# Selective scan: 512 columns of the second input product move from VectorE to GpSimd

### Which function is being tuned?

```
a       = -exp(A_log)                                    # channel x state
decay_n = exp(dt * a[:, n])                              # channel x position
fed_n   = (dt * x) * B[n]                                # B[n]: one value for each position
state_n[t] = decay_n[t] * state_n[t-1] + fed_n[t]        # each sequence starts from zero
y      += state_n * C[n]                                 # summed over the 16 states
```

### Which lines change?

GpSimd makes a second product in each step, columns 0 to 511 of the second half of the channels, once the second scan of the step before is over. VectorE makes columns 512 to 1023. A new semaphore, `fed_first_ready`, tells VectorE that GpSimd's part is there; the second scan waits for it.

```diff
@@ gpsimd
                         pool.wait_ge(s.state_ready.sem, s.state_ready.at(n * 2 + -2))
                         nc.gpsimd.tensor_tensor(fed[:, 0, :], dtx[:, 0, :], b_all[:, r, :], ALU.mult).then_inc(s.input_ready.up(trips), 1)
 
+                        pool.wait_ge(s.state_ready.sem, s.state_ready.at(n * 2 + -1))
+                        nc.gpsimd.tensor_tensor(fed[:, 1, :512], dtx[:, 1, :512], b_all[:, r, :512], ALU.mult).then_inc(s.fed_first_ready.up(trips), 1)
+
@@ vector
                         dve.wait_ge(s.state_ready.sem, s.state_ready.at(n * 2 + -1))
-                        nc.vector.tensor_tensor(fed[:, 1, :], dtx[:, 1, :], b_all[:, r, :], ALU.mult).then_inc(s.fed_ready.up(trips), 1)
+                        nc.vector.tensor_tensor(fed[:, 1, 512:], dtx[:, 1, 512:], b_all[:, r, 512:], ALU.mult).then_inc(s.fed_ready.up(trips), 1)
                         for c in range(DC):
                             dve.wait_ge(s.decay_ready.sem, s.decay_ready.at(n * 2 + c))
                             if c == 0:
                                 dve.wait_ge(s.input_ready.sem, s.input_ready.at(n))
                             else:
                                 dve.wait_ge(s.fed_ready.sem, s.fed_ready.at(n))
+                                dve.wait_ge(s.fed_first_ready.sem, s.fed_first_ready.at(n))
 
```

More of the change, by code:

```diff
@@ L299 @@
     "sums_ready", "sums_used", "wq_ready", "wT_psum", "wT_ready", "spread_ready",
-    "masked_ready", "limits_ready", "limitsT_psum", "limitsT_ready", "exponents_ready", "values_spread",
+    "masked_ready", "fed_first_ready", "limits_ready", "limitsT_psum", "limitsT_ready", "exponents_ready", "values_spread",
     "read_psum", "read_copied", "read_turned", "mask_ready", "seeded", "oT_rest_ready", "onward_ready",
```

### What does the profiler show before the change?

The page is one execution under the profiler, slowest core; times in us unless marked ns, Lnnn a source line. Parts: engine busy times, 40 slices in busy tenths (PEclk is TensorE's granted clock), DMA queues, the critical chain, the costliest instruction groups (busy, mean ns, idle before and its releaser), DMA issues. The chain is left out here.

```text
span 1809.8 us, 30480 instructions
## 1 busy us (share of the span) xinstructions
PE 1535.3 (85%) x11168; PEld 1117.0 (62%) x11168; DVE 1319.2 (73%) x2278; ACT 861.2 (48%) x1354; POOL 462.1 (26%) x531
## 2 busy tenths in 40 slices
PE   6899999999899998457778769989998768989864
PEld 5678888888797566122366534579986335746631
DVE  3289999999775774689888584557777843668687
ACT  3356777666524363544344412445666322526544
POOL 2233444433243341155305101320000000415200
PEclk9999999999999998778898989999999899999875
DMA  4000000001000000100010002010000320010000
GB/s 158 24 21 29 29 29 29 23 20 29 1 13 11 4 3 8 38 0 0 0 50 5 12 20 119 2 42 8 16 18 30 112 77 33 2 63 2 1 1 24
DMA packets 18294, 49.99 MB, mean 28 GB/s; under 512 B 2050, under 2 KB 8578, under 8 KB 17028
## 3 DMA queue, kind: packets, MB, share of 16 engines
q1 hardware_dynamic: 18180, 48.44, 8.0%
HBM read 47.39 MB, written 1.05 MB: 27 GB/s over the span
## 5 line engine op out<-in xcount | busy, mean ns | idle before, releaser
L2277 DVE SCALAR_TENSOR_TENSOR arena<-psum,arena 128x1016 f32<-128x1016 f32 (+2 forms) x240 | 303.5, 1265 | 35.9 <-ACT arena L2214 30.2
L915 DVE TENSOR_REDUCE limits<-psum 128x4 f32<-128x512 f32 (+2 forms) x256 | 148.0, 620 | 78.8 <-PE psum L770 48.7
L2123 PE MATMUL psum<-ssm_XT_hi,ssm_split 128*128 128x512 f32 x640 | 194.5, 406 | 11.8 <-POOL ssm_split L2082 5.7
L883 ACT ACTIVATE PT<-psum 128x1024 f32<-128x1024 f32 x112 | 108.6, 1021 | 105.7 <-PE psum L801 105.7
L2214 ACT ACTIVATE arena<-psum,arena 128x1024 f32<-128x1024 f32 x80 | 89.2, 1115 | 105.9 <-PE psum L2123 104.6
L2123 PEld LDWEIGHTS psum<-ssm_XT_hi,ssm_split 128*128 128x128 f32 x640 | 116.2, 191 | 37.1 <-POOL ssm_split L2082 11.0
L770 PE MATMUL psum<-K,QR 32*128 32x256 f32 (+1 forms) x320 | 112.7, 421 | 6.1 <-DVE limits L915 5.0
L2081 POOL TENSOR_TENSOR ssm_split<-arena,const 128x256 fp32r<-128x256 f32 x80 | 58.5, 731 | 198.9 <-PE psum L2123 196.0
L2123 PE MATMUL psum<-ssm_XT_lo,ssm_split 128*128 128x512 f32 x320 | 101.0, 397 | 0.0
L427 PE MATMUL psum<-const 128*128 128x512 bf16 x262 | 80.7, 421 | 15.1 <-PEq L610 4.1
L2968 POOL TENSOR_TENSOR fed<-dtx,b_all 128x1024 f32<-128x1024 f32 x16 | 67.3, 4208 | 83.6 <-DVE state L3045 51.6
(11 more groups left out here) (486 smaller groups left out, 3737.5 us busy)
## 6 DMA issues: line engine op xcount, KB each, us to landing
expert_mask<-in_expert_masks SPq DMA_DIRECT2D x32, 256.0 KB, 3.0
arena<-in_ssm_in SPq DMA_DIRECT2D x16, 384.0 KB, 3.1
arena<-in_L_xattn SPq DMA_DIRECT2D x1, 5120.0 KB, 16.0
arena<-in_ssm_in SPq DMA_DIRECT2D x16, 256.0 KB, 3.0
arena<-in_L_ffn SPq DMA_DIRECT2D x1, 2592.0 KB, 9.2
arena<-in_L_xattn SPq DMA_DIRECT2D x2, 1280.0 KB, 9.2
arena<-in_L_ffn SPq DMA_DIRECT2D x1, 2176.0 KB, 9.0
ssm_gated<-in_ssm_z SPq DMA_DIRECT2D x4, 512.0 KB, 5.4
```

What stands on the lines that cost most here:

```text
L883: nc.scalar.activation(PT[:, u % 2, 2 * k:2 * k + 2, :, :].rearrange("p r h q -> p (r h q)"), p.psum[:, (2 + 2 * k) * 512:(4 + 2 * k) * 51 ...
L915: ins = nc.vector.tensor_reduce(limits[:, u % 2, r, :, k], score_bank(r)[:, :].rearrange("p (h k) -> p h k", h=4)[:, :, lo:hi], AX.X, ALU. ...
L2123: ins = nc.tensor.matmul(bank[tile_bank(r, tile) + half][:, :], w_part(tile, kw, c), x_part(kx, c, slice(half * 512, (half + 1) * 512)), s ...
L2277: ins = nc.vector.scalar_tensor_tensor(out[:, :, ago:], product[:, :, :P - ago], tap, out[:, :, ago:], ALU.mult, ALU.add)
```

### How long did it take before?

| | before |
|---|---|
| median of 3 runs | 1809.48 us |
| the profiled execution | 1811.62 us |
| its span | 1809.8 us |
| VectorE busy over the span | 1319.2 us (73%) |
| GpSimd busy over the span | 462.1 us (26%) |
| the scan loop's stretch | 771 to 900 us |
| VectorE busy in it | 124.38 of 129 us |
| GpSimd busy in it | 67.33 of 129 us |
| ScalarE busy in it | 51.68 of 129 us |

### What was predicted before the run?

The prediction took the 16-step scan loop to be bound by VectorE: 1.1 us lost, 0.53 won and about 0.1 for handovers make +0.7 us a step, times 16 +11 us, so 1820.5 us, range 1813 to 1830.

### What happened to the run time?

The edit cost 0.73% of the run time.

| | before | after |
|---|---|---|
| median, 6 runs each | 1809.88 us (1808.7 to 1812.43) | 1823.97 us (1818.46 to 1826.06) |
| the profiled execution | 1811.62 us | 1825.33 us |
| its span | 1809.8 us | 1823.3 us |
| VectorE busy over the span | 1319.2 us | 1329.5 us |
| GpSimd busy over the span | 462.1 us | 480.9 us |

The kernel is slower by 14.1 us; the ratio is 1.0073, with a 95% interval of 1.0058 to 1.0088.

A forecast was written before the change was run, and what follows sets the result against it.

The forecast's parts named there:

- no room for the new product: Scan loop: the reads' 2.24 us window, where GpSimd can progress, is already full with its first product.
- the new product has to stand alone: Scan loop: the new 512-column product, about 1.1 us, runs with VectorE blocked or waiting for it at the second scan.
- The sum in the loop: Each of 16 steps loses 1.1 us and wins 0.53 us: +0.6 us a step before handovers.
- the handing over from one engine to the other: Scan loop: two handovers a step cost about 0.1 us, raising the loss to +0.7 us a step.
- The worse course: Scan loop: first scan precedes the new product, GpSimd's next long product delays the second scan; near +1.1 us a step, 1827 us.
- The way to a gain: Scan loop: new product ends within the 7.2 us step, full 8.5 us won, 1801 us; chance of faster 0.12.

The follow-up runs named there:

- a second comparison: The changed kernel measured once more, unaltered, beside the kernel before at 1811.16 us and the one with longer steps: 1824.05 us, ratio 1.0079.

### Why was the prediction right, and what it mis-sized?

The main cause, shown: GpSimd's new product, which reads SBUF, and VectorE's instructions with two SBUF operands did not run at the same time, so the work that was moved still holds VectorE, and for longer than VectorE had needed for it. VectorE's product of 512 columns, 0.69 us when left alone, became 1.77 us. The step of the scan loop went from 7.76 to 8.32 us and the loop from 126.79 to 135.43 us, 8.6 of the 14.1 us that the kernel lost. Where the other 5 us come from is open.

- The prediction said that GpSimd had no room for the new product, however idle it looked. Right. GpSimd's long product was busy for 4.26 us in a step, but worked in 2.24 us of them, beside VectorE's reads with an operand in PSUM; the second scan shut it out for the rest. With VectorE's product reading one operand from PSUM, the long product of the first step took 2.35 us.
- It said that the new product has to stand alone. Right. With it left out, the step was 7.23 us. With a product of 8 columns and two memsets in its place, of about the same length together, which read almost nothing from SBUF, it was 7.24 us. With the product kept and one operand of VectorE's moved to PSUM, it was 7.71 us, and the kernel took 1810.57 us beside 1810.88 before, the same.
- The Trainium skill (SBUF — State Buffer, "Who interferes with whom") says that a VectorE instruction with two SBUF inputs contends with a GpSimd one that reads SBUF and not with one that only writes it, calls it an exclusive lock, and says that "Issue order, not op shape, decides who blocks." The traces agree: memsets held nothing up, the product did, and a start 0.04 us earlier gave GpSimd's product the way for all of its time. They show it for the scan as well (3164 ns in place of 2268).
- The sum in the loop: half of VectorE's product won, 0.53 us a step, new product lost, 1.1 us. Right: the net of 0.6 measured 0.56 us.
- The term that was mis-sized is the handing over from one engine to the other, put at 0.1 us a step or 1.6 us in all, which no run shows. None is to be seen: the reads and scans kept their times, and the new step is the old one with 0.56 us added. The prediction had +11 us for the loop, where +8.6 was measured; the rest of that gap is rounding (0.57 to 0.6 us a step) and the first step, which lost only 0.35 us (10.62 against 10.27).
- The step that was missing is the time outside the loop, which the prediction put at nothing. The kernel took 5.4 us more than its loop explains, and 4.3 us in a second comparison. So the predicted 1820.5 us lay near 1823.97 partly by luck: one term was too large and another left out. The kernel before with nothing but one more VectorE operation of 0.60 us a step lost 13.1 us where its loop lost 9.3, so GpSimd's second product is not needed for such an excess. But the traces put it in different places. In both traces of the changed kernel 0.95 and 0.99 us of it lay ahead of the loop, which no longer loop can cause, and 1.4 us were the 16 matmuls just behind the loop, 3.50 us in place of 1.94, with a granted clock of 0.87 in place of 1.00 in that stretch; the kernel with the added VectorE operation had neither. The rest fell in different stages, and its cause is not settled.
- The worse course, in which the first scan gets in ahead of the new product and the next long product then holds the second scan (+1.1 us a step), did not occur: from the second step on GpSimd's product was first, by 0.03 to 0.06 us. The way to a gain, GpSimd merely slower and holding nothing up, would have given steps of 7.2 us. Those came only when GpSimd read nothing or next to nothing there.

### What carries over to other kernels?

Before work is moved from VectorE to GpSimd, look at what VectorE does while GpSimd would work, not at how idle GpSimd is: only VectorE instructions with an operand in PSUM, and its idle time, were open to GpSimd here (2.24 us of a 7.76 us step, already full). A GpSimd duration that is longer than the same form elsewhere (4.26 against 2.38 us) and ends with a VectorE instruction is the sign. If both must work at once, let one operand of VectorE's come from PSUM: that made the changed step 7.71 us instead of 8.32, no more than level with the 7.76 us before.

### What did the runs show of the hardware?

- The time for which one engine holds the other shows as busy, on either side: no wait of VectorE grew while the loop became 8.6 us longer, and the loss is only to be seen by comparing durations of one form (0.69 and 1.77 us).
- One instruction of a product of 1024 columns with nothing in its way took 2.35 us on GpSimd and 1.22 us on VectorE. Moving columns into a stretch where the two exclude each other thus costs twice what it frees: 1.10 us against 0.53 us for 512 columns. The Trainium skill (GPSIMD Engine Reference, "Elementwise — side-by-side cycle accounting") gives 4497 ns and 2293 ns for an addition of 2048 columns; the ratio there is 1.96 and here 1.93, so the trace agrees.
- Who waits is settled again at each instruction. In the first step of the kernel with one more VectorE operation, GpSimd's product first waited for VectorE's product (3.39 us in place of 2.35) and then held VectorE's next one, which took 2.84 us in place of 0.68.
- Not expected: a kernel need not gain or lose what its loop does. Two kernels whose loops were 8.54 and 8.25 us shorter than before were 4.6 and 7.7 us faster; with the loop 8.6 and 9.3 us longer, kernels were 14.1 and 13.1 us slower. One later stage of matmuls, with the same work in every trace, took 101.3 us at a granted clock of 1.00 in four traces, 103.4 us at 0.98 in one and 104.2 to 104.3 us at 0.97 in two. The longer time came with a shorter loop and with a longer one, and the changed kernel, traced twice, had 103.4 and 101.3 us. A difference of 3 us between single traces of such kernels can be this stage alone.
